# Softmax sums inverted once on token rows and turned back, a group's move put first in its queue, two normalisations put on GpSimd

## What was changed

The sums are turned to token rows by four transposes of TensorE (`sumT`), VectorE inverts one of the eight equal columns of each head, ScalarE spreads the inverse over eight columns, TensorE turns it back (`recT`), and VectorE multiplies the values by it out of PSUM. In the queue of moves the last group's attention values go before the last group's keys and queries. The normalisations of the input and of the output move from VectorE to GpSimd. To make room, the input's turn moves from step 8 to 15, the queries from 12 to 21, the projection from 16 to 17, and the work on VectorE with them. ScalarE copies the last hidden layer's high part in two pieces in place of four.

```diff
@@ -29,9 +29,9 @@
 FILLS = (
-    [("w3", -3, "act", 1), ("w3T", -3, "dve", 1), ("h2_0", -2, "act", 0), ("xT", 1, "act", 1), ("max1", 0, "act", 1),
-     ("h2_1", -2, "act", 0), ("q", 1, "act", 1), ("proj", -1, "act", 1), ("projT", -1, "dve", 1), ("h2_2", -2, "act", 0),
-     ("k", 1, "act", 1), ("max2", 0, "act", 1), ("h2_3", -2, "act", 0), ("x2T", -1, "act", 0), ("v", 1, "dve", 1)]
+    [("w3", -3, "act", 1), ("w3T", -3, "dve", 1), ("h2_0", -2, "act", 0), ("sumT", -1, "dve", 1), ("max1", 0, "act", 1),
+     ("h2_1", -2, "act", 0), ("recT", -1, "dve", 1), ("xT", 1, "act", 1), ("proj", -1, "act", 1), ("projT", -1, "dve", 1),
+     ("h2_2", -2, "act", 0), ("q", 1, "act", 1), ("k", 1, "act", 1), ("max2", 0, "act", 1), ("h2_3", -2, "act", 0), ("x2T", -1, "act", 0), ("v", 1, "dve", 1)]
     + [(f"{n}{o}", -1, e, bank) for o in range(HC) for n, e, bank in (("gate", "act", 1), ("up", "dve", 0))]
     + [("max3", 0, "act", 1), ("h1_0", -1, "act", 0), ("h1_1", -1, "act", 0), ("max0", 1, "act", 1),
        ("h1_2", -1, "act", 0), ("h1_3", -1, "act", 0)]
@@ -40,7 +40,7 @@
 H2_STEPS = [(0, 4, 4), (1, 8, 4), (2, 12, 8), (3, 20, 10)]
 H1_STEPS = [(0, 44, 4), (1, 48, 4), (2, 52, 8), (3, 60, 4)]
-MAX_TURNED = {10: 1, 26: 2, 43: 3, 58: 4}
+MAX_TURNED = {11: 1, 26: 2, 43: 3, 58: 4}
 ORDER = [f[0] for f in FILLS]
 STEADY = 4
@@ -160,6 +160,8 @@
         stats = [sb(f"stats{n}", [P, NT, 6]) for n in range(4)]
         mean_var = [sb(f"mean_var{n}", [P, NT, 2]) for n in range(4)]
         rstd = [sb(f"rstd{n}", [P, NT]) for n in range(4)]
+        inverse = sb("inverse", [P, NT * H, 1])
+        spread = sb("spread", [P, NT * H, D])
         minus_half = sb("minus_half", [P, NT])
@@ -203,8 +205,7 @@
         eps_added = [sem(f"eps_added{n}") for n in range(4)]
         rstd_done = [sem(f"rstd_done{n}") for n in range(4)]
         normed = [sem(f"normed{n}") for n in range(4)]
-        sums_inverted = sem("sums_inverted")
-        o_scaled = sem("o_scaled")
+        sums_spread = sem("sums_spread")
         o_hi_done = sem("o_hi_done")
         oT_split = sem("oT_split")
         x_hi_done = sem("x_hi_done")
@@ -240,7 +241,7 @@
         TURNED = 3 + 2 * HC
         WEIGHT_STEP = 4
-        BUSY_FIRST = {8: 8, 24: 2, 34: 23}
+        BUSY_FIRST = {15: 8, 24: 2, 34: 23}
         block = ctx.enter_context(nc.Block())
         counted = {eng.engine: [eng.alloc_register(f"counted{n}") for n in range(1 + G)]
@@ -328,15 +329,15 @@
                 if not valid(j):
                     return
-                wait_apart(sp, (o_emptied, 4 * j + g + 1), (o_scaled, j),
-                           *([(emptied["act"], fill_count(j, "x2T", "act"))] if valid(j - 1) else []))
+                wait_apart(sp, (o_emptied, 4 * j + g + 1),
+                           *([(emptied["act"], fill_count(j, "x2T", "act")), (emptied["dve"], fill_count(j, "recT", "dve"))] if valid(j - 1) else []))
                 for i in range(4):
                     h = 4 * g + i
                     sp.dma_start(o_chan[D * h:D * h + D], o_group[32 * i:32 * i + 2 * D, :]).then_inc(o_moved, 16)
             def body(b):
+                move_o(b - 1, 3)
                 move_kq(b, 3)
-                move_o(b - 1, 3)
                 move_max(b, 1)
                 move_max(b, 2)
                 if valid(b + 2) and (not isinstance(b, int) or b + 2 >= 1):
@@ -440,10 +441,16 @@
                 if u == 5 and valid(b - 3):
                     wait(pe, emptied["act"], fill_count(b, "w3", "act"))
                     turn(b, "w3T", lambda k: ffn_out[:, P * k:P * k + P])
-                if u == 8 and valid(b + 1):
+                if u == 9 and valid(b - 1):
+                    wait(pe, o_moved, 256 * b)
+                    turn(b, "sumT", lambda k: o_chan[:, 1, P * k:P * k + P])
+                if u == 13 and valid(b - 1):
+                    wait(pe, sums_spread, b)
+                    turn(b, "recT", lambda k: spread[:, H * k:H * k + H, :].rearrange("p h d -> p (h d)"))
+                if u == 15 and valid(b + 1):
                     wait(pe, normed[LN_IN], 4 * (b + 2))
                     turn(b, "xT", lambda k: x_in[:, k, :])
-                if u in (12, 24) and valid(b + 1):
+                if u in (21, 24) and valid(b + 1):
                     wait(pe, xT_split, b + 2)
                     a = u // 24
                     split_product(begin(b, "qk"[a]), [(lambda u: qkvp[:, u, C * a:C * a + C], lambda v: xT[:, v, :])]).then_inc(fill_done, 1)
@@ -457,10 +464,10 @@
                             last = nc.tensor.transpose(bank[0:4 * MROWS, P * k:P * k + P],
                                                        max_split[:, g % 2, k, :, :].rearrange("p m i -> p (m i)"), ident[:])
                         last.then_inc(fill_done, 1)
-                if u == 16 and valid(b - 1):
+                if u == 17 and valid(b - 1):
                     wait(pe, oT_split, b)
                     split_product(begin(b, "proj"), [(lambda u: qkvp[:, u, 3 * C:4 * C], lambda v: oT[:, v, :])]).then_inc(fill_done, 1)
-                if u == 18 and valid(b - 1):
+                if u == 19 and valid(b - 1):
                     wait(pe, emptied["act"], fill_count(b, "proj", "act"))
                     turn(b, "projT", lambda k: proj_out[:, P * k:P * k + P])
                 if 4 <= u < 30 and valid(b - 2):
@@ -609,17 +616,20 @@
                     empty(b, "w3", ffn_out[:], scale=s3[:, 0:1])
                 if u == 7 and valid(b - 2):
                     empty_h2(b, 0)
-                if u == 8 and valid(b + 1):
+                if u == 10 and valid(b - 1):
+                    act.wait_ge(emptied["dve"], fill_count(b, "sumT", "dve"))
+                    nc.scalar.activation(spread[:], inverse[:].broadcast_to([P, NT * H, D]), ACT.Identity).then_inc(sums_spread, 1)
+                if u == 15 and valid(b + 1):
                     wait(act, x2T_split, b - 1)
                     empty(b, "xT", turned[:])
-                if u == 12 and valid(b + 1):
+                if u == 21 and valid(b + 1):
                     wait(act, xT_split, b + 2)
                     empty(b, "q", turned[:], bias=qk_bias[:, 0:1])
                 if u in MAX_TURNED:
                     g = MAX_TURNED[u]
                     if valid(b + g // 4):
                         empty_maxima(b, g)
-                if u == 16 and valid(b - 1):
+                if u == 17 and valid(b - 1):
                     empty(b, "proj", proj_out[:], bias=proj_bias[:, 0:1])
                 if u in (11, 19, 29) and valid(b - 2):
                     empty_h2(b, {11: 1, 19: 2, 29: 3}[u])
@@ -648,11 +658,11 @@
                     act.wait_ge(emptied["act"], fill_count(b, f"gate{o}", "act"))
                     act.wait_ge(emptied["dve"], fill_count(b, f"up{o}", "dve"))
                     nc.scalar.activation(pre[:, o, :], pre[:, o, :], ACT.Tanh, scale=0.5).then_inc(tanh_done, 1)
-                if u in (44, 45, 46, 48) and valid(b - 2):
-                    k = min(u - 44, 3)
-                    if k % 2 == 0:
-                        wait(act, gelu_done, 4 * (b - 2) + 3 + k // 2)
-                    nc.scalar.activation(hid_b[:, 0, k, :], acts[:, k, :], ACT.Identity).then_inc(last_hi_done, 1)
+                if u in (44, 46) and valid(b - 2):
+                    half = (u - 44) // 2
+                    wait(act, gelu_done, 4 * (b - 2) + 3 + half)
+                    nc.scalar.activation(hid_b[:, 0, 2 * half:2 * half + 2, :], acts[:, 2 * half:2 * half + 2, :],
+                                         ACT.Identity).then_inc(last_hi_done, 1)
                 if u in (47, 51, 59, 63) and valid(b - 1):
                     o = (47, 51, 59, 63).index(u)
                     empty(b, f"h1_{o}", pre[:, o, :], scale=sh1[:, o:o + 1])
@@ -739,37 +749,35 @@
                 if u == 7 and valid(b - 3):
                     dve.wait_ge(emptied["dve"], fill_count(b, "w3T", "dve"))
                     take_stats(LN_OUT, y_out)
-                if u == 9 and valid(b + 1):
+                if u == 16 and valid(b + 1):
                     wait_apart(dve, (emptied["act"], fill_count(b, "xT", "act")))
                     nc.vector.tensor_copy(xT[:, 0, :], turned[:]).then_inc(x_hi_done, 1)
-                if u == 13 and valid(b - 3):
+                if u == 8 and valid(b - 3):
                     aggregate(LN_OUT, b - 3)
-                if 8 <= u < 12 and valid(b - 1):
-                    dve.wait_ge(o_moved, 256 * b)
-                    part = slice(P * (u - 8), P * (u - 7))
-                    nc.vector.reciprocal(o_chan[:, 1, part], o_chan[:, 1, part]).then_inc(sums_inverted, 1)
-                if u == 12 and valid(b - 1):
-                    dve.wait_ge(sums_inverted, 4 * b)
-                    nc.vector.tensor_tensor(o_chan[:, 0, :], o_chan[:, 0, :], o_chan[:, 1, :], ALU.mult).then_inc(o_scaled, 1)
-                    wait_apart(dve, (o_scaled, b), (oT_split, b - 1))
+                if u == 10 and valid(b - 1):
```

(46 more changed lines are left out.)

## What the kernel has to compute

```python
x = x + _layernorm(attn(_layernorm(x), qkv_w, qkv_b, proj_w, proj_b))
x = x + _layernorm(ffn(_layernorm(x), w1_w, w1_s, ..., w3_w, w3_s))

def attn(x, qkv_w, qkv_b, proj_w, proj_b):
    q, k, v = split_heads(x @ qkv_w + qkv_b)            # B=16, N=512, C=128, H=16, D=8
    attn = softmax(einsum('bnhd,bmhd->bhnm', q, k) * D ** -0.5, axis=-1)
    return einsum('bhnm,bmhd->bnhd', attn, v).reshape(b, n, c) @ proj_w + proj_b

def ffn(x, ...):                                        # 128 -> 512 -> 128
    h = silu(tlin(x, w1_w, w1_s)) * tlin(x, w2_w, w2_s)
    h = gelu(tlin(h, h1_w, h1_s))
    h = gelu(tlin(h, h2_w, h2_s))
    return tlin(h, w3_w, w3_s)
```

## Baseline

| | |
|---|---|
| time, three runs | 1500.95, 1505.39, 1509.3 us; median 1505.39 us |
| profiled execution | 1503.74 us, span 1501.9 us |
| TensorE (PE) busy | 1397.6 us, 93% |
| VectorE (DVE) busy | 1136.5 us, 76% |
| ScalarE (ACT) busy | 985.7 us, 66% |
| GpSimd (POOL) busy | 489.5 us, 33% |
| 636 to 660 us of the span | VectorE busy 23.62 us, TensorE 22.99 us of 24 |
| first and last start of the cast at L755, 16 of them | 133.3 and 1410.3 us |

### One profiled run, no edit

The page is one execution under the profiler, slowest core; times in us unless marked ns, Lnnn a source line. Parts: engine busy times, 40 slices in busy tenths (PEclk is TensorE's granted clock), DMA queues, the critical chain, the costliest instruction groups (busy, mean ns, idle before and its releaser), DMA issues. The chain is left out here.

```text
span 1501.9 us, 25494 instructions
## 1 busy us (share of the span) xinstructions
PE 1397.6 (93%) x7474; PEld 711.6 (47%) x7474; DVE 1136.5 (76%) x1967; ACT 985.7 (66%) x1654; POOL 489.5 (33%) x617
## 2 busy tenths in 40 slices
PE   7999999999999999999999999999999999999774
PEld 4444444544445454444445454444545444444453
DVE  4868778787978788787978878797878868784431
ACT  0655667677676767777677767767776767767332
POOL 2112224233333423333433423433342333332223
PEclk9999999999999999999999999999999999999988
DMA  5020202112120312112020211212031211200000
GB/s 133 16 54 15 57 17 50 24 40 37 32 39 14 60 18 48 30 36 37 17 53 15 57 22 41 34 35 34 14 60 18 50 29 30 39 21 12 11 0 14
DMA packets 54325, 51.17 MB, mean 34 GB/s; under 512 B 10232, under 2 KB 36216, under 8 KB 54264
## 3 DMA queue, kind: packets, MB, share of 16 engines
q1 hardware_dynamic: 54272, 50.50, 17.7%
HBM read 11.61 MB, written 4.19 MB: 11 GB/s over the span
## 5 line engine op out<-in xcount | busy, mean ns | idle before, releaser
L830 DVE TENSOR_REDUCE maxes<-s_ps 128x2 f32<-128x1024 f32 x506 | 615.2, 1216 | 215.4 <-PE s_ps L539 214.8
L669 ACT ACTIVATE probs<-sT_ps 128x512 f32<-128x512 f32 x1024 | 555.7, 597 | 313.9 <-PE sT_ps L520 312.1
L520 PE MATMUL sT_ps<-q_rows,k_rows 26*128 26x512 f32 x1024 | 277.8, 499 | 10.6 <-ACT probs L669 8.8
L552 PE MATMUL o_ps<-probs,v_cols 128*16 128x512 f32 x2048 | 274.3, 608 | 6.1 <-DVE o_group L708 6.0
L539 PE MATMUL s_ps<-k_rows,q_rows 24*128 24x512 f32 x1012 | 255.1, 500 | 14.6 <-DVE maxes L830 9.9
L520 PEld LDWEIGHTS sT_ps<-q_rows,k_rows 26*128 26x128 f32 x1024 | 103.5, 183 | 334.1 <-issue 201.2
L420 PE MATMUL fill_ps<-hid_a,h1T 128*128 128x512 f32 x768 | 227.1, 422 | 22.7 <-DVE hid_a L714 14.3
L420 PE MATMUL fill_ps<-hid_a,h2T 128*128 128x512 f32 x768 | 229.4, 417 | 4.9 <-ACT pre L579 4.7
L420 PEld LDWEIGHTS fill_ps<-hid_a,h1T 128*128 128x128 f32 x768 | 133.3, 191 | 85.7 <-issue 33.0
L420 PEld LDWEIGHTS fill_ps<-hid_a,h2T 128*128 128x128 f32 x768 | 132.7, 190 | 51.0 <-issue 21.6
L579 ACT ACTIVATE pre<-fill_ps,sh 128x512 f32<-128x512 f32 x128 | 88.0, 688 | 96.5 <-PE fill_ps L420 95.1
(11 more groups left out here) (102 smaller groups left out, 1653.7 us busy)
## 6 DMA issues: line engine op xcount, KB each, us to landing
q_rows<-q_split SPq DMA_DIRECT2D x256, 48.0 KB
k_rows<-k_split SPq DMA_DIRECT2D x256, 48.0 KB
o_chan<-o_group SPq DMA_DIRECT2D x256, 32.0 KB
x_in<-in_L_attn_x SPq DMA_DIRECT2D x16, 256.0 KB, 2.9
x_res<-in_L_attn_x SPq DMA_DIRECT2D x16, 256.0 KB, 3.3
out_x<-y_out SPq DMA_DIRECT2D x16, 256.0 KB, 3.2
q_rows<-max_rows SPq DMA_DIRECT2D x128, 8.0 KB
gated<-in_L_ffn_h_w SPq DMA_DIRECT2D x1, 1024.0 KB, 8.2
```

The lines of the kernel that those rows point to most:

```text
L520: nc.tensor.matmul(sT_ps[:, sT_bank(u), :], k_rows[strip, g, P * kt:P * kt + P], q_rows[strip, g, :], start=True, stop=True).then_inc(sT_d ...
L552: last = nc.tensor.matmul(o_ps[32 * i:32 * i + 2 * D, :], v_cols[:, kt, 4 * g + i, :], probs[:, t % 2, i, :], start=(kt == 0), stop=(kt == 3))
L669: nc.scalar.activation(probs[:, t % 2, i, :], sT_ps[:, sT_bank(u), :], ACT.Exp, scale=SCALE).then_inc(exp_done, 1)
L830: nc.vector.reduce_max(maxes[:, g % 2, qt, i:i + 2], banks, AX.X).then_inc(max_done, 1)
```

## A guess before measuring

VectorE was taken to decide where the change acts, busy 23.62 of 24 us. 3.5 - 1.2 - 0.84, about 1.4 us per iteration, over 16 iterations 23 us: 1505 - 23 = 1482 us, range 1462 to 1507 us.

## On the chip

The kernel now needs 6.7% more time.

The changed kernel took 1604.53 us, the median of four runs (1603.87 to 1609.1), beside 1503.17 us before: a ratio of 1.0674 with a 95% interval of 1.065 to 1.0699. It is 101 us slower.

A forecast was written before the change was run, and what follows sets the result against it.

The forecast's parts named there:

- the term for what the change adds on TensorE: Two turns of four transposes on TensorE, each delaying the next product 0.42 us: 0.84 us added per iteration.
- The crowding of VectorE at steps 20 to 26: Query split beside the post-attention normalisation keeps VectorE crowded there; 1.2 us of the loss per iteration stays.
- The gain: Attention output and input stretch: TensorE loses 3.5 us per iteration to VectorE; all but 1.2 us comes back.
- the relief of VectorE: Attention output and input stretch: reciprocals save 3.2 us, output normalisation moved saves 2.07 us; 5.3 us less queue.
- ScalarE's spread: One spread over 128x512 added on ScalarE, near 0.6 us, about offset by the merged hidden copies.
- the merged hidden copies: On ScalarE, said to save about as much as the spread costs, near 0.6 us.
- The cost of the turns: On TensorE, two turns of four transposes at 0.42 us each: 0.84 us per iteration.
- Moving the normalisations to GpSimd: Output's takes 2.07 us off VectorE's stretch; input's, 4 x 0.341 us, leaves the iteration's end, bringing little.
- The strongest way to the other side: TensorE waits 2 us each iteration at second turn or projection: about 1526 us; slower by over 0.5% given 0.10.
- the new order of the moves: Last group's values moved first in the queue should arrive before the sums are turned; no size given.

## Review

### Why the prediction was wrong

It forecast 1482 us, faster by 23, and the kernel takes 1604.53 us, slower by 101. The direction was wrong, and the range of 1462 to 1507 us missed it. The step that failed is the term for what the change adds on TensorE. It counted two turns of four transposes, 0.84 us per iteration, and put waits for the PSUM bank that the turns share with other products at nothing. In its place the runs showed 59.8 us of such waits, 3.7 us per iteration, and a lower clock with them.

**The main cause: TensorE stands still for its own scratch bank.** An iteration has 64 steps, four to a tile and two to a half tile; in each half tile TensorE computes new scores, and VectorE takes their row maximum before its other work. The change puts nine users of one PSUM bank of `fill_ps` into steps 9 to 26, where the kernel before had seven in steps 8 to 26. VectorE empties three of them (the turned sums, the turned inverse, the turned projection) at steps 10, 14 and 20, each behind a row maximum over scores of that half tile, and TensorE's next user of the bank stands at steps 11, 15 and 21, in the same half tile. TensorE works through its list in order, so it waits for a maximum of 1.22 us and the emptying. The profile after shows 22.6 + 21.6 + 15.6 = 59.8 us of such waits that were not there before. With only these three operations one step earlier in VectorE's list the kernel took 1536.52 us: 68 of the 101 us came back with no work removed. In the kernel before, one emptying made late in this way, nothing added, cost 36 us (1539.61 us). With the projection's copy alone moved earlier it took 1595.27 us, 9 us less where over 20 were expected, while the wait for maxima grew from 15.6 to 21.4 us.

**The clock took a second share.** The clock missing from the mean, (1 - granted clock) x span, is 34.5 us before and 62.7 us after, 28 us more. The kernel before has falls of the clock too, but fewer: added over windows of 1 us between 200 and 1300 us of the span, (1 - granted clock) comes to 8.5 us before and 27.3 us after. It is 17.1 us with the three emptyings early, 25.6 us with one emptying made late in the kernel before, and 32.5 us with the projection's copy alone moved, in line with that kernel's small gain. TensorE's busy time grew by 35.3 us, of which a run with eight added transposes an iteration in the kernel before explains 6.6. So idle time of 70.0, clock of about 28 and turns of about 7 make up, as an estimate, the 105.3 us between the two spans. The 4 us windows of one iteration of the kernel after show one such fall, with three windows with a stall 40 us ahead of it and another just ahead, at 644 to 648 (columns: PE, PEld, DVE, ACT, POOL busy and instructions, granted clock, DMA share, GB/s):

```profile
600.00:604.00 4.00, 2.52 (x19) 0.99 (x19) 2.22 (x3) 1.52 (x3) 1.29 (x1) 1.00 0.00 0
604.00:608.00 4.00, 4.00 (x25) 2.33 (x29) 2.78 (x3) 3.07 (x6) 1.28 (x1) 1.00 0.00 0
608.00:612.00 4.00, 2.44 (x17) 1.05 (x9) 2.69 (x5) 2.08 (x4) 0.00 (x0) 1.00 0.00 0
612.00:616.00 4.00, 4.00 (x25) 1.85 (x24) 3.46 (x13) 2.83 (x5) 1.52 (x3) 1.00 0.00 0
616.00:620.00 4.00, 2.54 (x16) 1.08 (x19) 4.00 (x6) 2.25 (x4) 2.05 (x2) 1.00 0.00 0
...
644.00:648.00 4.00, 3.18 (x14) 1.64 (x12) 3.76 (x7) 4.00 (x7) 3.31 (x6) 1.00 0.29 44
648.00:652.00 4.00, 4.00 (x16) 1.23 (x17) 1.06 (x2) 0.88 (x3) 4.00 (x2) 0.57 0.44 64
```

At 648 to 652 the mean of 0.57 is mostly the lower of the two levels, 1.2 GHz, and TensorE gets 16 matmuls done where a full window has 25. Which stalls bring a fall isn't settled: the stalls of 600 to 620 were followed by none at once. The Trainium skill, "TensorE: Matmul & The Clock Gate", section "A second HAM failure mode: psum-queue depth-cycling", tells of a kernel that cycles through PSUM banks, idles in small pieces between groups of matmuls and swings between both clock levels. The traces here agree on the small idle pieces: with one late emptying added to the kernel before, which adds waits of at most 2.1 us each, the granted clock fell from 0.977 to 0.968.

**The crowding of VectorE at steps 20 to 26 was named, and its price was about right.** The prediction left 1.2 us per iteration of lost time there, 19 us in all. It was a standstill of its own: two pieces of the normalisation after the projection took 1.56 us beside GpSimd's subtraction for the query split, held back a maximum, and TensorE's scores waited 1.46 to 1.57 us for it. With all four pieces behind the maximum, on top of the three earlier emptyings, the time fell further, from 1536.52 to 1521.48 us, 0.9 us per iteration, and the wait for maxima from 21.2 to 3.5 us. The median granted clock rose from 0.970 to 0.975 with it.

**The gain was overrated.** Of 3.5 us of loss per iteration, 2.3 were to come back. In one iteration of the kernel with all four repairs (three emptyings early and the normalisation behind the maximum), steps 12 to 24 take 656.46 - 643.08 = 13.38 us against 656.94 - 642.57 = 14.37 us before, with two turns more, that of the inverse and that of the input. So the relief of VectorE is real there: about 1.0 us net, and an estimate of 1.7 us with the turns at 0.35 us each. But steps 24 to 28 take 662.58 - 656.46 = 6.12 us against 662.06 - 656.94 = 5.12 us and give the 1.0 us back. About half of that is the maxima's turn waiting for ScalarE to empty the keys from the same bank (7.5 us in the whole span). The kernel before, at the start of steps 12, 24 and 28, in TensorE's timeline:

```profile
642.57 0.50 PE L520 MATMUL sT_ps<-q_rows,k_rows 26*128 26x512 f32 x2
...
656.94 0.50 PE L520 MATMUL sT_ps<-q_rows,k_rows 26*128 26x512 f32 x2
...
662.06 0.50 PE L520 MATMUL sT_ps<-q_rows,k_rows 26*128 26x512 f32 x2
```

The kernel with all four repairs at the same steps, and that wait:

```profile
643.08 0.50 PE L527 MATMUL sT_ps<-q_rows,k_rows 26*128 26x512 f32 x2
...
656.46 0.50 PE L527 MATMUL sT_ps<-q_rows,k_rows 26*128 26x512 f32 x2
...
660.60 0.60 PE L464 MATMUL fill_ps<-ident,max_split 128*8 128x128 f32 x4 [0.53 <-ACT turned L586]
...
662.58 0.50 PE L527 MATMUL sT_ps<-q_rows,k_rows 26*128 26x512 f32 x2
```

That is part of the 19 us that remain; the rest wasn't isolated.

**VectorE and ScalarE were relieved by less than the sums said.** VectorE was to lose 5.3 us per iteration in this stretch and 4 x 0.341 us at the iteration's end, 6.6 us together; its busy time fell by 4.3 us per iteration. 0.9 us of the difference is the normalisation after the projection, 17.8 us before and 32.6 us after. ScalarE's spread took 10.1 us in all, while the merged hidden copies, said to save about as much, saved 4.6 us (38.4 to 33.8 us). This shows in no wait of TensorE: it waits 7.8 us for ScalarE's exponentials, and 8.8 us before.

**The cost of the turns was overrated, and the direction did not hang on it.** 0.84 us per iteration were charged for two turns, 13 us in all. The kernel before with eight transposes an iteration added took 1507.55 us, 4 us more than without them.

**Moving the normalisations to GpSimd was right.** With them back on VectorE and the three emptyings early, the kernel took 1545.84 us in place of 1536.52. A piece of the output's takes 0.796 us on GpSimd and took 0.517 on VectorE, but no wait of TensorE in the trace is for it.

**The strongest way to the other side came near the mechanism and missed its place.** That way, which the prediction put at about 1526 us, had TensorE wait 2 us an iteration at the second turn or the projection for the chain of turn, inversion, spread and turn back. The chain was hardly late. Its first turn waits 5.4 us in the whole span for the moved sums, which the new order of the moves was to bring in time; the second turn has no wait for the spread, neither here nor with the three emptyings early, and the projection's product waits for the split 2.3 us. What was late is the emptying of the bank for work that does not depend on the chain at all: the maxima's turn, the input's turn and the query product. The prediction added durations and never asked who wants the bank next.

### What to carry to other kernels

When a product is put into a scratch bank, find the next user of that bank in TensorE's order and the place of the emptying in the other engine's order. If the emptying stands behind something that needs a later product of TensorE, and TensorE reaches the next user before the emptying is done, every iteration has a standstill, whatever work was saved. Here moving three operations by one place in one list was worth 68 us, three times the 23 us that the whole change was forecast to bring.

### What the runs showed of the hardware that I had not expected

- A standstill costs more than its length. One late emptying gave 24.8 us of added idle time and 36 us of added time; the granted clock fell from 0.977 to 0.968, and busy time rose by 11.7 us with the same instructions.
- A 128x128 normalisation piece takes VectorE 0.349 us on the mean with the four pieces behind the maximum, and 0.551 us where two of the four run beside GpSimd's subtraction of two 128x512 tiles: 1.56 us for these two and 0.59 us for the other two. The kernel before has it too: four pieces of the output's normalisation took 2.07 us at 648.98, beside the same subtraction. The Trainium skill, "GPSIMD Engine Reference", section "8. Key points", says that GpSimd shares its SBUF interfaces with VectorE and contends with VectorE's instructions in a 2-port perf mode or with two SBUF inputs. The numbers fit such contention; which of the two conditions this instruction meets is shown by no run here.
- Eight more transposes an iteration, 128 in all, raised TensorE's busy time by 6.6 us and the time by 4 us, although one turn puts off the next product by 0.35 to 0.42 us. TensorE's idle time fell by 1.5 us there, and its wait for maxima from 9.9 to 7.9 us; so a small part of the turns fell into time that was lost before. Where the rest of the 13 us went is not shown.
